# Attention through TensorE alone, a second pair in split float32r products, and the last output by tiles

**Profile.** How to read it: one execution, slowest core, us unless ns; L and a number is a source line. 1 busy time by engine, 2 the same in 40 slices (tenths; PEclk the granted TensorE clock), 3 DMA queues, 4 the chain that set the end, 5 groups by cost and what they waited for, 6 DMA issues and landing times.

```text
span 46.9 us, 996 instructions
## 1 busy us (share of the span) xinstructions
PE 43.1 (92%) x289; PEld 37.2 (79%) x289; DVE 37.9 (81%) x148; ACT 33.1 (71%) x106; POOL 9.9 (21%) x27
## 2 busy tenths in 40 slices
PE   3999999999999999999999999999999999999400
PEld 3999898986695998889776899769688879999200
DVE  0000999999999999999999999999999989999000
ACT  0900434659999699599974699996598699977400
POOL 3998273723050000000000030003003340000000
PEclk9999999999999999999999999999999999999999
DMA  0399950000000440320000252266341258634872
GB/s 0 30 328 375 317 177 6 0 0 0 14 0 0 112 115 4 128 96 0 0 0 0 60 120 51 17 220 137 73 102 19 61 110 190 203 126 148 274 250 97
DMA packets 7348, 4.64 MB, mean 99 GB/s; under 512 B 3632, under 2 KB 7088, under 8 KB 7344
## 3 DMA queue, kind: packets, MB, share of 16 engines
q1 hardware_dynamic: 7200, 4.33, 33.3%
q10 hardware_dynamic: 144, 0.27, 1.6%
HBM read 2.49 MB, written 2.10 MB: 98 GB/s over the span
## 4 chain that ended last, share of the span: by engine, by line
PE 92%; ACT 1%; issue 0%
PE bank L845 15%; PE bank L825 11%; PE bank L755 9%; PE bank L793 8%; PE bank L891 8%; PE bank L855 8%; PE bank L832 7%; PE bank L810 6%; PE bank L784 4%; PE bank L871 4%; PE bank L864 3%; PE bank L878 2%; PE bank L776 1%; PE bank L890 1%; PE bank L821 1%; PE bank L819 1%
## 5 line engine op out<-in xcount | busy, mean ns | idle before, releaser
L845 PE MATMUL bank<-attn_t,val 128*128 128x256 f32 x32 | 7.8, 382 | 0.0
L386 ACT ACTIVATE attn<-bank,exp_bias 128x256 f32<-128x256 f32 x16 | 7.5, 476 | 0.4 <-DVE exp_bias L573 0.4
L331 POOL COPY f_rows<-pooled 16x64 f32<-16x64 f32 x10 | 2.4, 236 | 22.9 <-DVE pooled L621 22.7
L845 PEld LDWEIGHTS bank<-attn_t,val 128*128 128x128 f32 x32 | 5.8, 190 | 1.7 <-issue 0.7
L500 DVE BATCH_NORM_STATS2 stats<-bank 128x6 f32<-128x256 f32 x8 | 3.2, 424 | 4.7 <-PE bank L784 4.7
L825 PE MATMUL bank<-xn,qm 128*128 128x256 f32 x24 | 6.2, 380 | 0.0
L565 DVE TENSOR_REDUCE neg_max<-bank 128x2 f32<-128x512 f32 x8 | 5.5, 685 | 0.0
L825 PEld LDWEIGHTS bank<-xn,qm 128*128 128x128 f32 x24 | 4.3, 190 | 1.4 <-ACT val L380 0.5
L392 ACT COPY attn_t<-bank 128x512 f32<-128x512 f32 x7 | 4.1, 590 | 1.8 <-PE bank L832 1.7
L755 PE MATMUL bank<-const-bfloat16-1.0 128*128 128x128 bf16 x41 | 4.2, 289 | 0.8 <-PEq L1024 0.8
L793 PEld LDWEIGHTS bank<-folded_w,xn 128*128 128x128 f32 x32 | 4.4, 191 | 0.6 <-issue 0.2
(11 more groups left out here) (86 smaller groups left out, 92.1 us busy)
## 6 DMA issues: line engine op xcount, KB each, us to landing
out<-y_sb SPq DMA_DIRECT2D x8, 128.0 KB, 1.8
x_sb<-x SPq DMA_DIRECT2D x3, 256.0 KB, 4.6
x_dram<-x_blocks SPq DMA_DIRECT2D x12, 64.0 KB, 1.8
x_rows<-x_dram SPq DMA_DIRECT2D x3, 256.0 KB, 2.7
first_sb<-first_params ACTq DMA_DIRECT2D x1, 259.0 KB, 3.4
x_sb<-x SPq DMA_DIRECT2D x2, 128.0 KB, 3.2
attn_dram<-attn_blocks SPq DMA_DIRECT2D x4, 64.0 KB, 2.0
attn_t<-attn_dram SPq DMA_DIRECT2D x1, 256.0 KB, 2.7
```

The lines of the kernel that those rows point to most:

```text
L386: last = nc.scalar.activation(attn[:, b, t], banks[SCORES_BANK[b]][:, t * TOK:(t + 1) * TOK], ACT.Exp, bias=exp_bias[:, b, t:t + 1], accum ...
L845: last = nc.tensor.matmul(banks[AV_BANK[v]][:, at:at + TOK], val[:, b, k, VALUE_AT:VALUE_AT + C], attn_keys(b, k), start=(k == 0), stop=(k ...
```

**Starting point.**

- time, median of 3: 49.03 us (48.73 to 49.14)
- profiled execution, its own time: 48.68 us
- its span in the trace: 46.9 us
- TensorE busy: 43.1 us, 92%
- VectorE busy: 37.9 us, 81%
- ScalarE busy: 33.1 us, 71%
- granted TensorE clock: 1.0 throughout

**Task.**

```python
# block 1, per image
xn = (x - mean) * rsqrt(var + 1e-3) * gamma + beta        # mean and var over the 256 tokens
q, k, v = xn @ Wq + bq, xn @ Wk + bk, xn @ Wv + bv
attn = softmax(q @ k.T * 128**-0.5)                        # 256 x 256
x1 = xn + (attn @ v) @ Wp + bp
# block 2, per image
f = maxpool2x2(x1 @ wf)                                    # 64 x 16
g = x1 @ wg                                                # 256 x 16
h = maxpool2x2(x1 @ wh)                                    # 64 x 64
y = gamma1 * (softmax(g @ f.T) @ h) @ wo + x1
```

**Modification.**

`ATTN_BY_DMA` goes, so image 0's attention is turned by TensorE and copied by ScalarE like the others. `SPLIT` is now set for images 4 to 7. The last unit's output (image 7) is made tile by tile in two banks: tile 0 is copied and stored by ScalarE, tile 1 copied by VectorE and stored by SyncE; ScalarE also issues the store of image 6. The bank tables and the order of calls on ScalarE, VectorE and TensorE are new.

```diff
--- before.py
+++ after.py
@@ -30,10 +30,11 @@
 SECOND_UNITS = ((0, 1), (2, 3), (4, 5), (6,), (7,))
 
 
-ATTN_BY_DMA = (0,)
 X1_BY_DMA = (0, 1, 2)
 
-SPLIT = (False, False, False, False, True)
+BY_TILE = (len(SECOND_UNITS) - 1,)
+
+SPLIT = (False, False, False, True, True)
 
 
...
@@ -95,8 +96,6 @@
         exp_rinv = sb("exp_rinv", [P, B, T])
         attn = sb("attn", [P, B, T, TOK])
         attn_t = sb("attn_t", [P, B, T * TOK])
-        attn_blocks = sb("attn_blocks", [P, len(ATTN_BY_DMA), T * TOK])
-        attn_dram = nc.dram_tensor("attn_dram", (len(ATTN_BY_DMA), P, P // S, S * T * T), F32)
         x1 = sb("x1", [P, B, TOK])
...
@@ -117,17 +116,18 @@
         y_sb = sb("y_sb", [P, B, T, C])
 
         banks = [bank(f"bank{n}") for n in range(8)]
-        X_BANK = (0, 2, 1, 5, 6)
-        QM_BANK = (0, 4, 1, 5, 4)
-        VAL_BANK = (4, 2, 7, 0, 3, 6, 0, 7)
-        SCORES_BANK = (0, 7, 1, 3, 6, 5, 4, 2)
-        ATTN_T_BANK = (None, 1, 2, 5, 5, 5, 3, 5)
-        AV_BANK = (3, 6, 4, 5, 4)
-        FGH_BANK = (3, 2, 3, 5, 2)
-        SECOND_BANK = (3, 2, 3, 5, 6)
-        BETA_BANK = (4, 4, 2, 2, 2)
-        Y_BANK = (7, 4, 3, 5, 2)
+        X_BANK = (0, 2, 1, 5, 0)
+        QM_BANK = (6, 2, 7, 3, 1)
+        VAL_BANK = (4, 6, 7, 6, 5, 1, 5, 2)
+        SCORES_BANK = (4, 2, 7, 4, 3, 7, 1, 2)
+        ATTN_T_BANK = (0, 0, 5, 3, 3, 6, 2, 6)
+        AV_BANK = (6, 7, 3, 2, 6)
+        FGH_BANK = (6, 7, 1, 2, 6)
+        SECOND_BANK = (1, 3, 1, 3, 5)
+        BETA_BANK = (7, 2, 6, 1, 1)
+        Y_BANK = (7, 2, 6, 7, 1)
         W_T_BANK, M_BANK, FOLDED_BANK = 1, 3, 4
+        Y_TILE_BANK = (1, 2)
         WARM_UP_BANK = 7
...
@@ -174,9 +174,6 @@
         attn_ready = sem("attn_ready")
         attn_turned = sem("attn_turned")
         attn_t_ready = sem("attn_t_ready")
-        attn_blocks_ready = sem("attn_blocks_ready")
-        attn_stored = [sem(f"attn_stored{n}") for n in range(len(ATTN_BY_DMA))]
-        attn_loaded = [sem(f"attn_loaded{n}") for n in range(len(ATTN_BY_DMA))]
         x1_blocks_ready = sem("x1_blocks_ready")
...
@@ -197,6 +194,8 @@
         beta_turned = sem("beta_turned")
         beta_t_ready = sem("beta_t_ready")
         y_done = sem("y_done")
+        y_tile_done = sem("y_tile_done")
+        y_tile_ready = [sem(f"y_tile_ready{t}") for t in range(T)]
         y_ready = [sem(f"y_ready{b}") for b in range(B)]
 
...
@@ -230,30 +229,10 @@
         def dram(m, b0, b1):
             return m[b0:b1].rearrange("b h w c -> b (h w) c").rearrange("b (p t) c -> p b t c", t=T)
 
...
-        def turned_on_pe(b):
-            return sum(1 for a in range(b + 1) if a not in ATTN_BY_DMA)
-
-        def attn_keys(b, k):
-            if b in ATTN_BY_DMA:
-                return attn_t[:, b].rearrange("p (i t k q) -> p k t i q", t=T, k=T, q=S)[:, k]
-            return attn_t[:, b, k * TOK:(k + 1) * TOK]
...
         @block.sync
         def _(sp):
-            def store_attn(b):
-                n = ATTN_BY_DMA.index(b)
-                sp.wait_ge(attn_blocks_ready, n + 1)
-                for i in range(P // S):
-                    sp.dma_start(attn_dram[n].rearrange("(j r) i f -> i r j f", r=S)[i],
-                                 attn_blocks[i * S:(i + 1) * S, n].rearrange("r (j f) -> r j f", j=P // S)
-                                 ).then_inc(attn_stored[n], 16)
-
-            def load_attn(b):
-                n = ATTN_BY_DMA.index(b)
-                sp.wait_ge(attn_stored[n], 16 * (P // S))
-                sp.dma_start(attn_t[:, b], attn_dram[n].rearrange("p i f -> p (i f)")).then_inc(attn_loaded[n], 16)
-
...
@@ -271,17 +250,20 @@
                 sp.wait_ge(y_ready[b], 1)
                 sp.dma_start(dram(out, b, b + 1), y_sb[:, b:b + 1]).then_inc(out_stored, 16)
 
+            def store_tile(t):
+                b = B - 1
+                sp.wait_ge(y_tile_ready[t], 1)
+                sp.dma_start(dram(out, b, b + 1)[:, :, t:t + 1], y_sb[:, b:b + 1, t:t + 1]).then_inc(out_stored, 16)
+
             sp.dma_start(x_sb[:, 0:1], dram(x, 0, 1)).then_inc(x_loaded[0], 16)
             sp.dma_start(x_sb[:, 1:2], dram(x, 1, 2)).then_inc(x_loaded[1], 16)
             sp.dma_start(x_sb[:, 2:4], dram(x, 2, 4)).then_inc(x_loaded[2], 16)
             sp.dma_start(x_sb[:, 4:6], dram(x, 4, 6)).then_inc(x_loaded[3], 16)
             sp.dma_start(x_sb[:, 6:8], dram(x, 6, 8)).then_inc(x_loaded[4], 16)
             sp.dma_start(second_sb[:], second_params).then_inc(second_loaded, 16)
-            store_attn(0)
-            load_attn(0)
             store_x1(0)
+            store_x1(1)
             load_x1(0)
-            store_x1(1)
             store_x1(2)
             load_x1(1)
             load_x1(2)
@@ -291,9 +273,8 @@
             store(3)
             store(4)
             store(5)
-            store(6)
-            store(7)
-            sp.wait_ge(out_stored, 16 * B)
+            store_tile(1)
+            sp.wait_ge(out_stored, 16 * (B + 1))
 
...
@@ -388,7 +369,7 @@
                 last.then_inc(exp_done, 1)
 
             def turned_attn(b):
-                act.wait_ge(attn_turned, turned_on_pe(b))
+                act.wait_ge(attn_turned, b + 1)
                 nc.scalar.copy(attn_t[:, b], banks[ATTN_T_BANK[b]][:]
                                ).then_inc(attn_t_ready, 1)
...
@@ -431,50 +412,65 @@
                 y = banks[Y_BANK[v]][:, 0:k * T * C].rearrange("p (t b c) -> p t b c", t=T, c=C)
                 nc.scalar.copy(y_sb[:, b], y[:, :, b - SECOND_UNITS[v][0]]).then_inc(y_ready[b], 1)
 
+            def output_tile(t):
+                b = B - 1
+                act.wait_ge(y_tile_done, t + 1)
+                nc.scalar.copy(y_sb[:, b, t], banks[Y_TILE_BANK[t]][:, 0:C]).then_inc(y_tile_ready[t], 1)
+
+            def store(b):
+                act.wait_ge(y_ready[b], 1)
+                act.dma_start(dram(out, b, b + 1), y_sb[:, b:b + 1]).then_inc(out_stored, 16)
+
+            def store_tile(t):
+                b = B - 1
+                act.wait_ge(y_tile_ready[t], 1)
+                act.dma_start(dram(out, b, b + 1)[:, :, t:t + 1], y_sb[:, b:b + 1, t:t + 1]).then_inc(out_stored, 16)
+
             weights_turned()
+            normalise(0)
             score_weights()
...
@@ -483,14 +479,16 @@
             second_exps(3)
             turned_beta(1)
             second_values(2)
+            second_exps(4)
             turned_beta(2)
-            second_exps(4)
+            second_values(3)
             turned_beta(3)
-            second_values(3)
             second_values(4)
             turned_beta(4)
             outputs(6)
-            outputs(7)
+            output_tile(0)
+            store(6)
+            store_tile(0)
 
...
@@ -584,12 +582,6 @@
                     last = nc.vector.tensor_scalar(attn[:, b, t], attn[:, b, t], exp_rinv[:, b, t:t + 1], None, ALU.mult)
                 last.then_inc(attn_ready, 1)
 
-            def transpose_attn(b):
-                n = ATTN_BY_DMA.index(b)
-                dve.wait_ge(attn_ready, b + 1)
-                nc.vector.transpose(attn_blocks[:, n].rearrange("p (j n q) -> p n j q", j=P // S, q=S),
-                                    attn[:, b].rearrange("p t (k j q) -> p (t k) j q", k=T, q=S)).then_inc(attn_blocks_ready, 1)
-
...
@@ -649,6 +641,11 @@
                 nc.vector.tensor_tensor(beta[:, v, 0:n], e2[:, v, 0:n], rinv2[:, v, 0:n].unsqueeze(2).to_broadcast([P, n, KEYS]),
                                         ALU.mult).then_inc(beta_ready, 1)
 
+            def output_tile(t):
+                b = B - 1
+                dve.wait_ge(y_tile_done, t + 1)
+                nc.vector.tensor_copy(y_sb[:, b, t], banks[Y_TILE_BANK[t]][:, 0:C]).then_inc(y_tile_ready[t], 1)
+
             statistics(0)
             aggregate(0)
...
@@ -659,94 +656,97 @@
             affine(1)
             value_weights()
             aggregate(2)
+            normalise(1)
             statistics(4)
             statistics(5)
-            normalise(1)
             affine(2)
             aggregate(3)
+            statistics(6)
+            statistics(7)
             maxima(0)
-            statistics(6)
-            exponent_bias(0)
-            statistics(7)
             affine(3)
             aggregate(4)
+            maxima(1)
+            exponent_bias(0)
+            split_x(3)
+            affine(4)
+            x_rest(3)
+            exponent_bias(1)
             invert(0)
             score_w_rest()
+            maxima(2)
+            split_x(4)
             divide(0)
-            affine(4)
-            transpose_attn(0)
-            maxima(1)
-            split_x(4)
-            exponent_bias(1)
             x_rest(4)
-            maxima(2)
+            exponent_bias(2)
             invert(1)
-            exponent_bias(2)
-            divide(1)
+            query_rest(3)
             maxima(3)
             invert(2)
+            divide(1)
+            divide(2)
+            maxima(4)
             exponent_bias(3)
-            divide(2)
```

(180 more changed lines are left out.)

**Effect.** The edit cost 1.3% of the run time.

| | before | after |
|---|---|---|
| median of all runs, same chip | 49.09 us (48.73 to 49.34, 4 runs) | 49.37 us (49.29 to 49.65, 4 runs) |
| the same in a later session | 49.20 us (48.59 to 49.78, 11 runs) | 49.43 us (49.09 to 49.68, 6 runs) |
| profiled execution, its own time | 48.68 us | 49.65 us |
| its span | 46.9 us | 47.9 us |

The ratio is 1.0133, 95% interval 1.0074 to 1.0193, and 1.0093 (1.0035 to 1.0151) in the later session. So the changed kernel is somewhat slower. These ratios leave out runs well above a kernel's fastest one, and that takes away part of the upper half of the kernel before, whose runs spread over 1.2 us; the medians of all runs differ by 0.28 and 0.23 us, 0.5 to 0.6%. The profiled execution of the changed kernel is the slowest of its four runs, the one of the kernel before lies at the low end of its own.

A forecast was written before the change was run, and what follows sets the result against it. TensorE and VectorE were taken as full, at nine tenths or more from about 5 to about 42 us. 49.03 + 0.6 (VectorE) - 0.3 (tail), with TensorE nil, gave about 49.3 us, 8 times in 10 between 48.7 and 49.9.

The forecast's parts named there:

- VectorE: Last softmax division waits behind about 1.0 us of added pace; late gaps absorb 0.3 to 0.5, leaving 0.6 us delay.
- gaps near the end: Small semaphore-latency gaps on VectorE from about 36.6 us, together some 0.9 us; another order may absorb 0.3 to 0.5.
- TensorE: Split scores save 0.28 us and the pair's queries 0.15; turning batch 0's attention adds 0.44, so the sum is nil.
- The tail: Last stores issued from two queues: last issue 0.4 us earlier, but the transfer rate caps the gain near 0.3 us.

**Why the prediction landed in its range, and which steps were wrong.**

The prediction was 49.3 us, from 48.7 to 49.9, and 49.37 us was measured. The size and the direction came out, but by luck: one of the two large terms of the sum, +0.6 us for VectorE, is not there, and a term that the sum did not have, the moment at which TensorE gets its full pace, stood in for it as far as the runs show.

**VectorE: +0.6 us forecast, at most 0.2 us found. This is the step that failed.** The prediction took VectorE, busy in nine tenths of every slice, for a limit that any added work must push back, less what gaps near the end take up. The work was counted well (three operations of 0.42, 0.68 and 0.73 us in the changed kernel); the gaps were not, as VectorE's idle time from 36.6 to 41.9 us of the kernel before is 0.38 us and not 0.9. But from the first product of the folded weights to VectorE's last outputs the changed kernel took 36.05 us and the kernel before 35.88, a loss of 0.17 us; and when VectorE was relieved of the two subtractions, some 1.25 us of its pace, in a trace with the same start, its last outputs began at 43.08 instead of 43.10 us, and 0.9 us of new idle time stood before its reciprocals. So its row of nines did not mean that it held the end: in that trace about a microsecond of its work could go without moving anything behind it. How much order matters was shown by the same split put into the old order: 52.32 us, 3.1 us slower, with TensorE waiting 1.8 and 1.4 us for the low parts.

**TensorE: nil forecast, near nil found.** Three float32r products of 0.12 us in place of 0.43 us of float32, against 0.44 us for turning one more image's attention: these prices were found in the changed kernel to the hundredth. What was not foreseen is that TensorE no longer holds the chain throughout: from 35.6 to 41.0 us it runs through VectorE's and ScalarE's softmax of the second block. And with one of three products left out for a pair, 0.7 us less for TensorE, the same stretch stayed at 36.04 us, and the chain of waits went through VectorE and ScalarE instead.

**The tail: -0.3 us forecast, -0.2 us found.** The forecast was that two queues issue the last stores sooner, and that the rate of the DMA engines caps the gain. The mechanism was right, the size a little large. From VectorE's last outputs to the end it took 4.99 us before and 4.80 and 4.72 us in two traces of the changed kernel; with the tail's change alone in the kernel before it was 4.77 us. The last store was issued 0.47 us sooner, but the DMA engines were then full, mostly at 330 to 360 GB/s and near 280 GB/s for the smaller packets of the halved stores, and the last stores took 0.2 to 0.3 us longer to land.

**The start: not in the sum at all.** In the profiled executions the changed kernel is 1.0 us longer, and all of it (1.02 us) is lost ahead of the first product of the folded weights, where both kernels have the same instructions on TensorE. TensorE got its full pace at 4.1 us in the one and at 6.6 us in the other; seven filler products in between took 0.41 and 0.72 us. Behind that point the change adds 0.17 us and saves 0.19 us, which is nothing.

**What made the measured 0.3 us.** As far as the runs show it, the main cause is that TensorE gets its full pace later, and not the work that was changed: in the two traces body and tail cancel and the start costs 1.02 us, and with a late start that reaches the full pace before x is there the two kernels took 53.03 us (before) and 52.95 us (changed). An estimate from the traces says the same: with the full pace at 4.1 us the start would end at 6.03 us, and with the changed kernel's 36.05 us of body and 4.8 us of tail its span would be 46.9 us, as that of the kernel before. That the start makes the difference of the medians too is argued, as only the profiled executions show when the full pace came.

What stays open is why it comes later in the changed kernel, as TensorE's instructions there are the same. In eleven traces, four of them with the late start, it came between 4.7 and 6.6 us in the seven that have the changed kernel's order, and between 3.7 and 4.7 us in the four that have the old one. That points at something of the kernel outside its first instructions. But each trace is a single execution, and those of the kernel before (48.68 us) and of the kernel before with the new tail (48.66 us) are at the low end of their runs' times. In the times, none of 10 runs of the changed kernel lies below 49.09 us, and 21 of 49 of the kernel before do. The rival is that an early start is worth less in the changed order, where VectorE and ScalarE are then the limit: with the late start TensorE waited 0.4 us for the low queries instead of 0.2, and the two kernels from which work was taken did reach below 49.09 us, in 1 of 4 runs without VectorE's subtractions and in 4 of 10 with two products instead of three. Neither was isolated.

**What to carry to other kernels.**

An engine at nine tenths or more need not hold the end: here 0.7 us of TensorE's work or 1.25 us of VectorE's could be left out without shortening the stretch in which it stood. What added work costs depends on where in the order it is put (nothing that could be measured in the new order, 3.1 us in the old one), and is found by taking the work away with all else in place, not by adding up durations. Cut a span at marks that both kernels have before the difference of two single traces is explained: here the whole microsecond lay ahead of anything that was changed. Splitting the last stores over two queues bought 0.2 us for 0.47 us of earlier issue, as the DMA engines had no more room.

**What the runs showed of the hardware.**

- TensorE's full pace came at 4.0, 4.1, 4.7, 5.3, 5.7, 6.6 and 6.6 us in seven traces with the same first instructions, with TensorE busy without a gap from 0.77 us to that moment. Between the earliest and latest trace of the two kernels, a delay of 2.5 us in it moved the first product of the folded weights by 1.02 us, 2% of the kernel. The granted clock of the views is 1.00 in all of these stretches; the pace has to be read from products of a known size (0.103 or 0.059 us each for seven of 128 columns).
- A float32r product of 512 columns takes 0.23 us of TensorE's pace and one of 256 columns 0.12 us, against 0.43 us for 256 columns in float32; three of them for one cost 0.36 us.
- The last 0.78 MB of the changed kernel's output moved mostly at 330 to 360 GB/s, and at 266 to 287 GB/s where its packets were of 512 instead of 1024 bytes. The time to landing of the last stores rose from 1.8 to 2.1 us when two queues issued them by halves.
